# A decoder layer with cross attention: probabilities times values in two runs of six key tiles for each batch instead of three of four

**Profile.** One profiled execution on the slowest core, in us unless ns is written; L12 is line 12 of the kernel. 1 busy time (PEld: TensorE's weight loads), 2 busy tenths in 40 slices (PEclk: granted clock), 3 DMA queues, 4 the chain that ended last, 5 costly groups with the idle time before them and its releaser, 6 DMA issues.

```text
span 563.6 us, 17063 instructions
## 1 busy us (share of the span) xinstructions
PE 510.6 (91%) x6481; PEld 427.9 (76%) x6481; DVE 395.5 (70%) x809; ACT 322.2 (57%) x500; POOL 286.2 (51%) x212
## 2 busy tenths in 40 slices
PE   2699998789999999999999999999999885999991
PEld 1466665367888888888888888888888783899991
DVE  4867578866777877878778788778787783434552
ACT  2466575236667667576576575665766562036760
POOL 4495426564774673664745737637552016523331
PEclk9989999879999999999999999999999997799996
DMA  6009004497755746638547467385374337411103
GB/s 251 1 2 322 27 3 101 80 189 173 166 148 129 164 110 163 144 91 189 119 112 164 128 145 163 86 188 128 91 166 95 73 115 271 163 50 50 48 24 121
DMA packets 30976, 69.77 MB, mean 124 GB/s; under 512 B 15148, under 2 KB 19372, under 8 KB 30852
## 3 DMA queue, kind: packets, MB, share of 16 engines
q1 hardware_dynamic: 29752, 66.77, 47.7%
q0 software_dynamic: 1184, 2.44, 1.2%
HBM read 27.88 MB, written 7.82 MB: 63 GB/s over the span
## 4 chain that ended last, share of the span: by engine, by line
PE 66%; SPq 4%; DVE 4%; DMA 3%; ACT 2%; issue 2%; POOL 2%; ACTq 0%; POOLq 0%
PE PS L1812 14%; PE PS L1836 14%; PE PS L1852 14%; PE PS L1999 7%; PE PS L255 5%; PE PS L2013 3%; PE PS L1865 2%; PE PS L1866 2%; PE PS L1867 2%; ACT k_full L269 2%; SPq L1169 1%; PE PS L1873 1%; SPq L1176 1%; PE PS L1861 1%; DVE chunk_max L1488 1%
## 5 line engine op out<-in xcount | busy, mean ns | idle before, releaser
L1488 DVE TENSOR_REDUCE chunk_max<-PS 128x1 f32<-128x500 f32 x336 | 212.4, 672 | 56.4 <-PE PS L1812 56.3
L1376 ACT ACTIVATE P<-PS 125x896 f32<-125x896 f32 x192 | 171.3, 914 | 127.0 <-PE PS L1836 124.8
L1812 PE MATMUL PS<-k_hi,q_block_hi 128*128 128x500 f32 x336 | 131.0, 439 | 4.7 <-DVE chunk_max L1488 2.6
L278 POOL TENSOR_TENSOR k_lo<-k_full,k_hi 128x500 fp32r<-128x500 f32 x48 | 60.5, 1263 | 132.2 <-ACT k_full L269 129.3
L1836 PE MATMUL PS<-q_stack,k_stack 97*125 97x224 f32 x768 | 121.4, 282 | 1.4 <-ACT P L1376 1.2
L1836 PEld LDWEIGHTS PS<-q_stack,k_stack 97*125 97x125 f32 x768 | 109.5, 191 | 15.2 <-ACT P L1376 5.4
L1852 PE MATMUL PS<-P,values 125*32 125x112 f32 x3072 | 83.8, 261 | 0.8 <-issue 0.7
L1852 PEld LDWEIGHTS PS<-P,values 125*32 125x32 f32 x3072 | 72.0, 110 | 15.4 <-issue 9.9
L1812 PEld LDWEIGHTS PS<-k_hi,q_block_hi 128*128 128x128 f32 x336 | 61.8, 194 | 24.4 <-DVE chunk_max L1488 12.3
L255 PE MATMUL PS<-mats,ctxT 128*125 128x128 f32 x384 | 50.9, 277 | 0.0
L255 PEld LDWEIGHTS PS<-mats,ctxT 128*125 128x125 f32 x384 | 48.0, 192 | 1.3 <-issue 0.7
(11 more groups left out here) (205 smaller groups left out, 705.0 us busy)
## 6 DMA issues: line engine op xcount, KB each, us to landing
k_stack<-k_hi SPq DMA_DIRECT2D x128, 187.5 KB, 4.5
ctxT<-ctx_in SPq DMA_DIRECT2D x16, 750.0 KB, 4.3
k_stack<-k_lo SPq DMA_DIRECT2D x64, 187.5 KB, 4.5
slots<-slots_in SPq DMA_DIRECT2D x1, 4615.0 KB
experts<-wgu_in SPq DMA_DIRECT2D x8, 512.0 KB, 6.1
experts<-wd_in SPq DMA_DIRECT2D x8, 256.0 KB, 6.9
q_stack<-neg_rows SPq DMA_DIRECT2D x112, 0.5 KB, 1.7
tokens<-slots SPq DMA_DIRECT2D x21, 65.0 KB, 1.9
```

Of the source, the lines that this page charges most:

```text
L278: nc.gpsimd.tensor_tensor(k_lo[:, j, k], k_full[:, k], k_hi[:, j, k].bitcast(F32), ALU.subtract).then_inc(k_lo_ready, 1)
L1376: nc.scalar.activation(P[:, t % RING, :].rearrange("p (a n) -> p a n", a=2), PS[0:KR, 2 * (t % 2):2 * (t % 2) + 2, 0:HALF], ACT.Exp).then_ ...
L1488: nc.vector.tensor_reduce(out=chunk_max[:, n // KC, n % KC:n % KC + 1], in_=PS[:, max_bank(b, n), 0:KW], axis=AX.X, op=ALU.max).then_inc(m ...
L1812: nc.tensor.matmul(PS[:, max_bank(b, n), 0:KW], q_block_hi[:, j, 128 * t:128 * t + 128], k_hi[:, j, KW * c:KW * c + KW], start=True, stop= ...
```

**Timings so far.**

- time, median of 3: 566.91 us (565.48 to 567.53)
- profiled execution, span from first to last instruction: 563.6 us
- its mean granted TensorE clock: 0.965
- PE busy: 510.6 us (91%)
- DVE busy: 395.5 us (70%)
- ACT busy: 322.2 us (57%)
- POOL busy: 286.2 us (51%)
- share of the chain that ended last, by engine: PE 66%; SPq 4%; DVE 4%; DMA 3%; ACT 2%

**Reference program.**

```python
def _layernorm(x, axis=-1, eps=1e-05):
    m = jnp.mean(x, axis=axis, keepdims=True)
    v = jnp.var(x, axis=axis, keepdims=True)
    return (x - m) / jnp.sqrt(v + eps)

def _L0_xattn_ref(query, value, wq, bq, wk, bk, wv, bv, wo, bo):
    D_MODEL, NUM_HEADS, DEPTH = 128, 16, 8
    q = _split_heads(query @ wq.T + bq, B)
    k = _split_heads(value @ wk.T + bk, B)
    v = _split_heads(value @ wv.T + bv, B)
    scale = jnp.sqrt(jnp.asarray(DEPTH, dtype=q.dtype))
    scores = jnp.einsum('bhqd,bhkd->bhqk', q, k) / scale
    attn = jax.nn.softmax(scores, axis=-1)
    ctx = jnp.einsum('bhqk,bhkd->bhqd', attn, v)
    ctx = ctx.transpose(0, 2, 1, 3).reshape(B, -1, D_MODEL)
    return ctx @ wo.T + bo

# x: (16, 56, 128), ctx_1024: (16, 1500, 128), float32
x = x + _L0_attn_ref(_layernorm(x), ...)
x = x + _L0_xattn_ref(_layernorm(x), ctx_1024, wq, bq, wk, bk, wv, bv, wo, bo)
x = x + _L0_ffn_ref(_layernorm(x), gate_w, wg, wu, wd)
```

**Change tried.**

`P` gets eight buffers instead of six, and tile t of a batch takes buffer (12 j + t) mod 8 (j is the batch's parity), since 12 is no multiple of 8. The probabilities are weighed in two runs of six tiles, in slots 0 and 6, instead of three runs of four in slots 0, 5 and 9. Three of the 21 maximum products change place: one goes from the front of slot 5 to the front of slot 6, one from the back of slot 9 to the back of slot 6 (slot 5 keeps its last one; slot 6 had one product and has three). The unrounded keys are written to the place of `k_lo`, and GpSimd subtracts in place; the buffer `k_full` and ScalarE's wait for the split of the batch before go away.

```diff
--- before.py
+++ after.py
@@ -209,7 +209,6 @@
 
 
         ctxT = sb("ctxT", [128, 2, S])
-        k_full = sb("k_full", [128, S])
         k_hi = sb("k_hi", [128, 2, S], F32R)
         k_lo = sb("k_lo", [128, 2, S], F32R)
         max_turn = sb("max_turn", [128, 2, 128])
@@ -258,15 +257,13 @@
 
         def read_keys(act, b, j, u, c, bank=MISC):
 
-            if later(b, 1):
-                act.wait_ge(k_lo_ready, KC * (b - 1) + c + 1)
             act.wait_ge(k_projected, KC * b + c + 1)
             k = slice(KW * c, KW * c + KW)
             if c == 0 and later(b, 2):
                 act.wait_ge(stack_loaded[j], 16 * STACK_DMAS * u)
                 act.wait_ge(max_scored, QT7 * KC * (b - 1))
             nc.scalar.activation(k_hi[:, j, k], bank[:, 0:KW], ACT.Identity, bias=COL["bk"]).then_inc(k_hi_ready, 1)
-            nc.scalar.activation(k_full[:, k], bank[:, 0:KW], ACT.Identity, bias=COL["bk"]).then_inc(k_ready, 1)
+            nc.scalar.activation(k_lo[:, j, k].bitcast(F32), bank[:, 0:KW], ACT.Identity, bias=COL["bk"]).then_inc(k_ready, 1)
 
         def split_keys(pool, b, j, u):
 
@@ -275,7 +272,7 @@
             for c in range(KC):
                 pool.wait_ge(k_ready, KC * b + c + 1)
                 k = slice(KW * c, KW * c + KW)
-                nc.gpsimd.tensor_tensor(k_lo[:, j, k], k_full[:, k], k_hi[:, j, k].bitcast(F32), ALU.subtract
+                nc.gpsimd.tensor_tensor(k_lo[:, j, k], k_lo[:, j, k].bitcast(F32), k_hi[:, j, k].bitcast(F32), ALU.subtract
                                         ).then_inc(k_lo_ready, 1)
 
         def read_values(dve, b, j, c, bank=MISC):
@@ -949,11 +946,11 @@
 
 
             EARLY = 8
-            MAX_PLACES = [(2, 0, 2), (0, 0, 0), (1, 2, 0), (1, 0, 0), (0, 1, 0), (1, 0, 1),
-                          (1, 0, 0), (1, 0, 0), (1, 0, 0), (2, 1, 1), (0, 0, 1), (0, 1, 1)]
+            MAX_PLACES = [(2, 0, 2), (0, 0, 0), (1, 2, 0), (1, 0, 0), (0, 1, 0), (0, 0, 1),
+                          (2, 0, 1), (1, 0, 0), (1, 0, 0), (2, 1, 0), (0, 0, 1), (0, 1, 1)]
             KEY_SLOTS, VALUE_SLOTS, TURN_SLOTS = [3, 5, 7], [1, 2, 4], [3, 8]
             SUMS_SLOT, DEN_SLOT, INVERT_SLOTS, SCALE_SLOT, OUT_SLOT = 1, 2, [3, 4], 4, 8
-            RING, QUAD, WEIGH_SLOTS = 6, 4, [0, 5, 9]
+            RING, RUN, WEIGH_SLOTS = 8, 6, [0, 6]
             HALF_TILES = [slice(0, -(-HALF // 128)), slice(-(-HALF // 128), QT7)]
             HALF_ROWS = HALF_TILES[0].stop
             TURNING_BANKS = [4, 5, 7]
@@ -1369,11 +1366,11 @@
                         r = slice(0, HALF_TILES[a].stop - HALF_TILES[a].start)
                         nc.scalar.mul(neg_rows[r, j, a, :], turn_bank(b, j, a)[r, 0:128], -1.0).then_inc(rows_ready, 1)
 
-                    def exps(b, t):
+                    def exps(b, j, t):
                         act.wait_ge(s_done, KT * b + t + 1)
                         if later(b, 1) or t >= RING:
                             act.wait_ge(pv_done, KT * b + t - RING + 1)
-                        nc.scalar.activation(P[:, t % RING, :].rearrange("p (a n) -> p a n", a=2),
+                        nc.scalar.activation(P[:, (KT * j + t) % RING, :].rearrange("p (a n) -> p a n", a=2),
                                              PS[0:KR, 2 * (t % 2):2 * (t % 2) + 2, 0:HALF], ACT.Exp).then_inc(p_ready, 1)
 
                     def copy_sums(b):
@@ -1394,7 +1391,7 @@
                             early = j == 1 and t == TURN_SLOTS[1]
                             if exists(b + 1, B) and early:
                                 negate_rows(b + 1, 1 - j, u + 1, 1)
-                            exps(b, t)
+                            exps(b, j, t)
                             if isinstance(b, int) and b == B - 1 and t == 6:
                                 exp_weights(0)
                             if exists(b + 2, B) and t in KEY_SLOTS:
@@ -1850,7 +1847,7 @@
                             for k in range(4):
                                 g = 4 * r + k
                                 last = nc.tensor.matmul(PS[32 * k:32 * k + 32, 6, 2 * N * r:2 * N * r + 2 * N],
-                                                        values[:, j, t, g, :], P[:, t % RING, 2 * N * g:2 * N * g + 2 * N],
+                                                        values[:, j, t, g, :], P[:, (KT * j + t) % RING, 2 * N * g:2 * N * g + 2 * N],
                                                         start=(t == 0 and r == 0), stop=(t == KT - 1),
                                                         skip_group_check=True)
                         last.then_inc(pv_done, 1)
@@ -1961,11 +1958,11 @@
                                     max_scores(mb, mj, n)
                             if t in WEIGH_SLOTS:
                                 q = WEIGH_SLOTS.index(t) - 1
-                                for w in range(QUAD):
+                                for w in range(RUN):
                                     if q >= 0:
-                                        weigh(b, j, QUAD * q + w)
+                                        weigh(b, j, RUN * q + w)
                                     elif later(b, 1):
-                                        weigh(b - 1, 1 - j, KT - QUAD + w)
+                                        weigh(b - 1, 1 - j, KT - RUN + w)
                             if exists(mb, B):
                                 for n in third:
                                     max_scores(mb, mj, n)
@@ -1974,8 +1971,8 @@
 
                     pipelined(pe, period, B)
 
-                    for w in range(QUAD):
-                        weigh(B - 1, 1, KT - QUAD + w)
+                    for w in range(RUN):
+                        weigh(B - 1, 1, KT - RUN + w)
                     denominators(B - 1)
                     project_out(PAIRS - 1)
                     turn_group(2)
```

**Effect.** Slower: a run takes 4.1% more time than it did.

The changed kernel took 591.49 us (median, 588.97 to 592.83) against 566.6 us before on the same chip: ratio 1.041, 95% interval 1.0368 to 1.0452. It is slower by 24.9 us. The profiled execution took 591.89 us, with a span of 589.8 us and a mean granted clock of 0.962 (before: 0.965).

What follows compares the result with a forecast made beforehand. The prediction took TensorE to set the pace in cross attention (busy 247.74 of 250 us) and summed -3.0 - 0.5 + 0.8 - 0.5 (waits), about -3.2 us, to 563.7 us, between 560.0 and 568.0.

Steps and rivals of the forecast that it cites:

- A run fewer saves its way out: Cross attention: the first maximum product behind a run costs 0.19 us extra; one run fewer in sixteen batches saves 3.0 us.
- The way in: TensorE's entry into a run in cross attention: no row separates it; one run fewer taken to save 0.5 us, all batches.
- Two more tiles behind the last batch: End of cross attention: six tiles left to weigh instead of four, with nothing beside them, adding 0.8 us.
- The waits saved and added: TensorE's waits in cross attention: those saved and added cancel within 1 us; entered in the sum as -0.5 us.
- the maximum wait ahead of the third run: Before the change, TensorE stands still 0.23 us, and its weight load 0.41 us, for a maximum there.
- The way to the other side: Without the third run, exponentials and maxima fall behind 0.6 us per batch, 9.6 us in all: 573.3 us; slower: chance 0.14.
- The in-place split: Keys split in place: takes a wait off ScalarE and shortens nothing on TensorE's path.

**Why the prediction was wrong.**

**The cause.** The change is 24.9 us slower (591.49 against 566.6 us) because two of the three runs of probabilities times values, those in slots 5 and 9 (a slot is the work on one tile of keys, twelve to a batch), stood where TensorE would otherwise have waited for a latency, and the change took them away from there. Behind the key projection of slot 5, ScalarE's two copies of the keys hold one of three PSUM banks for about 1.25 us, while VectorE works off a backlog of row maxima in the others; the run of four, 1.67 us long, covered that. Behind the transposed maxima of slot 8, the shift rows travel over ScalarE and three DMAs for 3.9 us until the scores of tile 0 can start, and VectorE and ScalarE catch up meanwhile; the run of slot 9 covered that (5.1 and 5.4 us lay between before, in even and odd batches). With runs in slots 0 and 6 alone, 0.9 us of waits appear in slots 5 and 6 and 0.6 to 0.9 us in slots 9 to 11 of each batch. Against them stand 0.32 us saved. A batch went from 22.57 and 22.04 us to 24.09 and 23.24 us.

**What shows it.** Keys split in place and eight buffers, with three runs and the old places of the maximum products (the old deal), took 569.11 us against 569.0 us for the kernel before beside it: no part of the loss. Two runs with the old deal took 593.74 us, as much as the whole change, though there the waits of TensorE ended with VectorE's maxima. The new deal with three runs took 577.15 us, so the deal alone costs 8 us, but under two runs undoing it brings nothing: the costs do not add up. Moving one product from the front of slot 6 back to that of slot 5 took 1.13 us out of slot 6 and put 1.15 us into slot 5. With VectorE's maxima cut from 672 to 413 ns and ScalarE's exponentials from 915 to 541 ns, two runs took 585.44 us and three 559.94 us: the gap of 25.5 us stayed (in a batch of the steady part 1.24 and 1.20 us, where the change has 1.5 and 1.2 us). In that kernel with two runs the waits of TensorE ended with ScalarE's key copy (0.71 us in each batch, slots 5 and 6) and the transfer of the shift rows (0.74 to 0.79 us, slots 9 to 11), and in the changed kernel the scores of tile 0 started 0.12 to 0.14 us after that transfer had landed, in every batch between 230 and 405 us. With the maxima alone lightened, slots 5 and 6 and slots 9 to 11 kept their lengths within 0.01 us.

**Step by step.**

- *A run fewer saves its way out, 0.19 us in each batch.* Right, 0.20 us after. The Trainium skill, "TensorEngine Tiling (Array Packing)", section Key Properties, says that changing the tiling mode drains TensorE; the traces agree in so far as the first 128-column product behind a run of 32-column ones takes 0.19 us longer.
- *The way in costs 0.5 us in all batches.* Too small: runs of 1.67 and 2.44 us give an estimate of 0.13 us in each batch, 2.1 us in all. The saving was 5.1 us, not 3.5 us.
- *Two more tiles behind the last batch cost 0.8 us.* About right by itself: from the scores of the last tile to the denominators behind it 3.0 us lay before and 3.6 us after. But the last two batches lost 5.0 us in all, of which about 2.4 us was two runs of six drawn out to 3.81 and 3.46 us in a stretch whose granted clock was 0.86.
- *The waits saved and added cancel within 1 us (-0.5 us in the sum).* This is the step that failed. The new waits came to 1.5 to 1.8 us in each batch, about 26 us in sixteen. I had balanced how much work VectorE and ScalarE have, and had not asked what each run stood over: the row of the maximum wait ahead of the third run was taken as a wait to be saved, and the transfer of the shift rows was not in the sum.
- *The way to the other side: exponentials and maxima fall behind in every batch, 9.6 us.* The right sign and half of the place: the new waits of slots 9 to 11, where the third run had been, come to about 12 us in sixteen batches (0.9 and 0.6 us each), and the 14 us of slots 5 and 6 were not in it. Not the mechanism: with the maxima shortened by 39% and the exponentials by 41% the gap stayed. It was given too small a chance.
- *The in-place split does nothing on TensorE's path.* Right: 569.11 against 569.0 us.

**What stays open.** In the changed kernel itself several waits end within a few tenths of a microsecond of one another, and lightening one engine only lets the next be seen: with VectorE's maxima halved, slots 5 and 6 stayed at 6.01 us, behind the key copy alone. No run shortened the key copies, added a fourth to the three banks that take turns, or sent the shift rows earlier, and none put a run back in slot 5 or in slot 9 alone, so how much of the 24.9 us each would bring back is not shown. With two runs and the old deal the last waits were for VectorE's maxima, and no run lightened VectorE there. That the runs covered these latencies rests on the slot lengths and on the gap that lightening did not close. The 2.2 us lost up to the first denominators were not traced, and what lowered the granted clock at the end was not tested.

**What to carry to other kernels.**

In a pipeline bound by one engine, a block of independent work on it is worth more than its own length: list for each block which latencies (a bank held, a copy, a DMA and what follows it) run while it does, before merging or moving blocks. Saving a switch of 0.3 us is a loss if the block had covered 0.9 us. When a wait seems to come from a slower engine, lighten that engine and see whether the gap between the two versions closes; if it does not, look for a fixed chain. The Trainium skill, "Perfetto Trace Analysis", section Optimization Strategy, says of a gap that repeats on the engine that should be saturated that it can mean too little PSUM for the next tile; the wait in slot 6, in every batch and for one bank of three, agrees with that (0.71 us, with VectorE and ScalarE lightened), though no run had a fourth bank. The one ahead of tile 0 (0.74 to 0.79 us) was a transfer.

**What the runs showed that I had not expected.**

- A long run idles the other engines as well: around a run of six VectorE stood idle 1.7 to 2.2 us and ScalarE 3.1 us; around runs of four in the kernel before these were 0.7 to 1.0 us and 1.3 to 2.3 us.
- Three short DMAs of the shift rows took 0.5 to 0.6 us each to issue and 1.6 to 1.7 us to land. The chain from transposition to scores was 3.9 us in odd batches with ScalarE's exponentials at 915 ns and at 541 ns, and fell from 3.9 to 3.6 us in even ones.
- Gaps at the end of cross attention (TensorE busy 12.13 of 16 us) were followed by a granted clock of 0.86 over 22 us, and runs of six took up to 3.81 us in place of 2.44 us. The kernel before had 13.92 of 16 us busy in the stretch that answers to it, and 1.00 behind it.
